# Four edits in a four-layer transformer kernel: a three-operation division, a moved key stack, a reordered accumulation, one added wait

### What does this kernel compute?

```python
# layer 1, feed-forward: the weights of the two best of 8 experts
probs = softmax(mla_out @ router_w + router_b)
topw, topi = top_k(probs, 2);  topw = topw / (topw.sum(-1, keepdims=True) + 1e-08)
combine = sum(one_hot(topi, 8) * topw[..., None], axis=-2)      # then sum_e combine_e * expert_e

# layer 2, feed-forward: a shared expert and two experts chosen by hash of the token number
shared = silu(xf @ sw1 + sb1) * (xf @ sw3 + sb3) @ sw2 + sb2
out = (shared + (y_hash0 + y_hash1) / 2) / 2

# layer 3, attention: 16 heads of 8, each with two softmax maps of 4 features
a1 = softmax(q1 @ k1.T / 2);  a2 = softmax(q2 @ k2.T / 2)
lam = exp(dot(lq1, lk1)) - exp(dot(lq2, lk2)) + 0.2
attn_output = (a1 - lam * a2) @ v * 0.8
x = x + attn_output @ Wo.T + bo
```

### What does the change do?

Four edits. In the last attention lambda is stored negated and the division is a reciprocal, one multiplication of both maps' results by it, and one multiply-add, in place of five operations; and PE's second key stack, with ACT's copy of it, moves from the second slot to the third. In the hashed mixture the second shared product comes after the hashed products. In the two-of-eight mixture POOL waits for the routing weights before its first operation.

```diff
@@ attention
-        on2 = sb("on2", [P, H // 2, vd])
+        on2 = sb("on2", [P, H // 2, 2, vd])
...
-                per = 4 if differs else 1
+                per = 2 if differs else 1
...
-                        sums = rec[:].rearrange("p (h s) -> p h s", s=2)
-                        parts = turned[:, :, 0:vd].rearrange("p (h s) c -> p h s c", s=2)
+                        parts = turned[:, :, 0:vd]
                         out = on[:, u, 64 * half:64 * half + 64].rearrange("p (h c) -> p h c", c=vd)
-                        wide = [P, H // 2, vd]
-                        c(dve.tensor_tensor(sums[:, :, 1], sums[:, :, 1], m["lam"][:, 0:1].broadcast_to([P, H // 2]), ALU.mult))
-                        c(dve.tensor_tensor(on2[:], parts[:, :, 1, :], sums[:, :, 1].unsqueeze(2).broadcast_to(wide), ALU.mult))
-                        c(dve.tensor_tensor(out, parts[:, :, 0, :], sums[:, :, 0].unsqueeze(2).broadcast_to(wide), ALU.mult))
-                        dve.tensor_tensor(out, out, on2[:], ALU.subtract).then_inc(on_done, 1)
+                        c(dve.tensor_tensor(on2[:].rearrange("p h s c -> p (h s) c"), parts, rec[:].unsqueeze(2).broadcast_to([P, H, vd]),
+                                            ALU.mult))
+                        dve.scalar_tensor_tensor(out, on2[:, :, 1, :], m["lam"][:, 0:1], on2[:, :, 0, :], ALU.mult, ALU.add)\
+                            .then_inc(on_done, 1)
...
@@ attention, ACT, step_32
                         exp(b, u, 1)
-                    if there(b, 1):
-                        k_keep(b + 1, v, 1)
                     if there(b, -1):
                         u_keep(b - 1, 1)
                     if there(b, 0):
                         exp(b, u, 2)
+                    if there(b, 1):
+                        k_keep(b + 1, v, 1)
...
@@ attention, PE, step_32
                         turn_back(b - 1, 0)
-                    if there(b, 1):
-                        k_stack(b + 1, v, 1)
                     if there(b, -1):
                         values(b - 1, v, 1)
                     if there(b, 0):
                         slot(b, u, 2)
                         less_maximum(b, 2)
+                    if there(b, 1):
+                        k_stack(b + 1, v, 1)
                     if there(b, -1):
                         turn_back(b - 1, 1)
...
@@ top_two_mixture, POOL
             def _(pool):
+                pool.wait_ge(w_ready, 1)
+
...
@@ hashed_mixture, PE
-                    for k in range(2):
+                    def shared(k, stop):
                         pe.wait_ge(hslo_ready, 2 * g + k + 1)
-                        product(y_ps[:], [w["w2"][:, k, :] for w in (w_hi, w_lo)], [hs_hi[:, k, :], hs_lo[:, k, :]], False, False)
+                        return product(y_ps[:], [w["w2"][:, k, :] for w in (w_hi, w_lo)], [hs_hi[:, k, :], hs_lo[:, k, :]], False, stop)
+
+                    shared(0, False)
                     for k in range(2):
                         pe.wait_ge(hrhi_ready, 2 * g + k + 1)
                         pe.wait_ge(hrlo_ready, 2 * g + k + 1)
                         for r in range(8):
...
-                    last_op.then_inc(y_done, 1)
+                    shared(1, True).then_inc(y_done, 1)
...
@@ load
-                dve.scalar_tensor_tensor(m["lam"][:], ls[:, 0:1], LAMBDA_INIT, ls[:, 1:2], ALU.add, ALU.subtract)
+                dve.scalar_tensor_tensor(m["lam"][:], ls[:, 1:2], -LAMBDA_INIT, ls[:, 0:1], ALU.add, ALU.subtract)
```

More of the change, by code:

```diff
@@ L1981, in step @@
                         for r in range(8):
-                            last_op = product(y_ps[:, 64 * r:64 * r + 64], [w["down"][:, HASHED[k][r], :] for w in (w_hi, w_lo)],
-                                              [hr_hi[:, k, r, :], hr_lo[:, k, r, :]], False, k == 1 and r == 7)
-                    last_op.then_inc(y_done, 1)
+                            product(y_ps[:, 64 * r:64 * r + 64], [w["down"][:, HASHED[k][r], :] for w in (w_hi, w_lo)],
+                                    [hr_hi[:, k, r, :], hr_lo[:, k, r, :]], False, False)
+                    shared(1, True).then_inc(y_done, 1)
                 over_batches(pe, step, NG)
```

### Where does the old version spend its time?

How to read it: one execution, slowest core, us unless ns; L and a number is a source line. 1 busy time by engine, 2 the same in 40 slices (tenths; PEclk the granted TensorE clock), 3 DMA queues, 4 the chain that set the end, 5 groups by cost and what they waited for, 6 DMA issues and landing times. The chain is left out here.

```text
span 1873.5 us, 66887 instructions
## 1 busy us (share of the span) xinstructions
PE 1617.2 (86%) x27248; PEld 1256.8 (67%) x27248; DVE 1250.8 (67%) x3277; ACT 1231.8 (66%) x2296; POOL 487.5 (26%) x728
## 2 busy tenths in 40 slices
PE   2999868876776999889997999978789999986998
PEld 2888747762334888657775777744477777775887
DVE  3799657756224676564456787757668888885665
ACT  1899537754223898678874666645467778772888
POOL 2111226662004222178881111122310110103000
PEclk9999869987996999989998999989989999995999
DMA  7200000000001000000000000000010000000000
GB/s 280 51 3 3 2 1 2 2 2 1 3 3 68 3 3 3 2 1 2 2 2 2 2 3 2 2 2 2 22 72 3 3 3 3 3 3 1 16 18 17
DMA packets 18831, 29.05 MB, mean 16 GB/s; under 512 B 11466, under 2 KB 15963, under 8 KB 17380
## 3 DMA queue, kind: packets, MB, share of 16 engines
q1 hardware_dynamic: 18100, 21.96, 3.4%
q10 hardware_dynamic: 432, 2.83, 0.4%
HBM read 22.68 MB, written 2.10 MB: 13 GB/s over the span
## 5 line engine op out<-in xcount | busy, mean ns | idle before, releaser
L356 DVE TENSOR_REDUCE a_mx<-a_s 128x8 f16<-128x1024 f32 x320 | 390.9, 1222 | 155.8 <-PE a_s L672 155.8
L518 ACT ACTIVATE big<-a_s 128x1024 f32<-128x1024 f32 x256 | 263.0, 1027 | 48.8 <-PE a_s L686 45.9
L238 POOL COPY a_vx<-a_v 128x128 f32<-128x128 f32 (+1 forms) x128 | 35.6, 278 | 666.0 <-issue 629.8
L686 PE MATMUL a_s<-negident,a_mx 128*128 128x128 f16 x2560 | 198.4, 221 | 0.0
L686 PEld LDWEIGHTS a_s<-negident,a_mx 128*128 128x128 f16 x2560 | 156.8, 99 | 22.1 <-issue 0.8
L672 PE MATMUL a_s<-a_kst,a_qst 32*128 32x128 f16 x2560 | 128.2, 218 | 34.6 <-ACT big L518 28.2
L1318 POOL TENSOR_TENSOR m_h_lo<-m_h,m_h_hi 128x512 f16<-128x512 f32 x128 | 147.1, 1171 | 41.2 <-PE m_z_ps L1268 32.0
L672 PEld LDWEIGHTS a_s<-a_kst,a_qst 32*128 32x128 f16 x2560 | 73.7, 93 | 104.4 <-issue 81.9
L700 PE MATMUL a_o<-big,a_vx 128*32 128x128 f32 x4096 | 139.2, 277 | 0.0
L524 ACT ACTIVATE a_u<-a_o 128x512 f32<-128x512 f32 x160 | 95.9, 599 | 58.5 <-PE a_o L700 58.5
L1211 DVE SCALAR_TENSOR_TENSOR x_all<-m_z_ps,m_wgt_s,x_all 128x128 f32<-128x128 f32 x256 | 72.2, 344 | 83.3 <-PE m_z_ps L1268 82.6
(11 more groups left out here) (356 smaller groups left out, 5224.8 us busy)
## 6 DMA issues: line engine op xcount, KB each, us to landing
pool<-in_e_w SPq DMA_DIRECT2D x2, 2048.0 KB, 10.1
ctxT<-in_ctxT ACTq DMA_DIRECT2D x1, 2048.0 KB, 9.5
x_all<-in_x SPq DMA_DIRECT2D x4, 512.0 KB, 13.0
pool<-in_m_w SPq DMA_DIRECT2D x2, 1024.0 KB, 6.1
pool<-in_z_wa SPq DMA_DIRECT2D x1, 2048.0 KB, 7.8
pool<-in_z_wb SPq DMA_DIRECT2D x1, 2048.0 KB, 12.3
out<-z_o SPq DMA_DIRECT2D x32, 64.0 KB, 1.6
mats<-in_mats SPq DMA_DIRECT2D x1, 1472.0 KB
```

The lines of the kernel that those rows point to most:

```text
L356: dve.tensor_reduce(mx[:, p % 2, :], s_ps[:, pair(p)].rearrange("p i j t -> p (i j) t"), AX.X, ALU.max).then_inc(mx_ready, 1)
L518: act.activation(pr[:, u if NH == 1 else p // 2, pair(p)], s_ps[:, pair(p)], ACT.Exp, scale=scale).then_inc(p_ready, 1)
L686: last = pe.matmul(s_ps[:, i, j, :], mx[:, p % 2, 4 * n + j:4 * n + j + 1].broadcast_to([P, P]), m["negident"][:], start=False, stop=True, ...
```

### What were the times without the change?

| | before |
|---|---|
| median of 3 runs (lowest to highest) | 1876.03 us (1875.04 to 1877.84) |
| profiled execution, its own time / its span | 1875.29 us / 1873.5 us |
| mean granted PE clock | 0.939 |
| busy PE / DVE / ACT / POOL | 86% / 67% / 66% / 26% |
| last attention, first and last `L369` (of 64, two a step) | 1383.3 and 1689.7 us |
| starts of PE's score slots in one step of it | 1499.98, 1502.77, 1505.04, 1507.66, next step 1509.94 us |
| DVE division there: `L361`, `L367`, `L368`, `L369`, `L370`, mean ns | 247, 168, 224, 224, 236 |
| hashed mixture, first and last hashed product into `s_y_ps` | 1262.1 and 1347.9 us |
| two-of-eight mixture: low parts on POOL (`L1318`), first and last | 796.8 and 978.3 us |

### What was expected?

The prediction took each of three changed stages to be bounded by a short loop between engines. Gains of some 10, about 9 and 3 us summed to 22 us, so 1854 us, expected range 1843 to 1866 us.

### Did it help?

Run time went down by 1.2%.

The changed kernel takes 1853.11 us (median of 4 runs, 1852.63 to 1854.81) against 1875.53 us (4 runs): ratio 0.9877, 95% interval 0.9865 to 0.9888, 22.4 us less. Its profiled execution took 1852.82 us, with a span of 1851.0 us.

The account below looks back on a forecast made before the run.

Parts of the forecast that it names:

- The last attention, forecast 10 us: Last attention: second key stack (0.65 us) fills PE's 0.81 us idle in the third slot; some 10 us over 32 steps.
- the forecast's 0.35 less: Last attention: gain of about 0.35 us a step, with the hand-over, once the maximum the third slot needs binds.
- The slowdown named as the strongest risk: Moved stack delays turn-back, division and maximum, 0.4 us a step; late POOL starves experts, 5 us: 1885 us; slower 0.04.
- The shorter division: Last attention: DVE's division, about 1.1 to 0.75 us twice a step, off the loop but keeps the next maximum early.
- Steps without weight pieces: Last attention: steps without weight pieces gain less than the about 0.35 us a step.
- The hashed mixture, forecast 9 us: Hashed mixture: hashed products (1.6 us) run in PE's 1.65 us wait; 1.1 us in each of eight groups, about 9 us.
- The two-of-eight mixture, forecast 3 us: Two-of-eight mixture: POOL held back, routing weights some 7 us earlier, POOL starts some 6 us later; 3 us gained.

### Why the prediction held, and which of its terms did not

**The main cause.** Two stages that each run in a short loop of engines got a shorter period, and the gain of each reached the end. In the last attention PE's own work in one slot went into idle time of the next, and a shorter division let DVE follow; in the hashed mixture a wait of 1.65 us a group for one operand was filled with products that were ready. With only the hashed order changed the kernel took 1864.5 us against 1875.4, 10.9 us less; with only the two edits of the last attention it took 1864.0 against 1876.6, 12.6 us less. The sum, 23.5, is the measured 22.4 us within the spread; POOL's wait in the two-of-eight mixture adds nothing that the whole-kernel times can show. The forecast of 1854 us met 1853.1.

**The last attention, forecast 10 us, measured 10.9 in the stage and 12.6 in the whole kernel (interval 10.5 to 16.7).** The forecast said that the second key stack stood in the slot where PE was the limit and that the next slot had idle time for it, so that the second slot would shrink until the row maximum that the third needs binds. That happened as put: in the step looked at, the slot went from 2.79 to 2.48 us (the forecast's 0.35 less is 2.44), the other three stayed at 2.28, 2.27 and 2.62. The slowdown named as the strongest risk, a late turn-back and a late maximum behind the moved stack, did not come in the changed kernel. The shorter division was put down as off the loop, but needed to keep the next maximum early. That is the part that the runs make sharper: with the stack moved and the old division the kernel took 1873.5 us, with the short division and the stack in its old place 1874.6, against 1875.4 before; neither is worth much, and together they are worth 12.6. (The division shrank from 1.10 to about 0.84 us of DVE's time; forecast 0.75.) With the old division the second slot was 0.42 us shorter, but the maximum behind the division ended later and the following slots grew by 0.26 and 0.15 us. So DVE is on the loop as soon as the stack is moved.

What the forecast did not have is that most of the 0.26 us that the slot behind the old division grew came from POOL: in 26 steps the old division's last subtraction ran beside POOL's addition and took 0.48 us, and the third slot 2.53 or 2.54; in two steps where it took 0.24 and 0.25 us the third slot took 2.30. Steps without weight pieces (parts of the weights that ACT and DVE split beside the attention) were expected to gain less. That was the wrong way round: the second slot, 2.79 us before in both kinds, now takes 2.37 us in most steps without them, 0.42 less, and 2.48 in 15 of the 16 with them, 0.31 less. So the mean gain over the 63 half steps is 10.9 us / 31.5 = 0.35 us a step, and the term came out a little larger.

**The hashed mixture, forecast 9 us, measured 11.3 in the stage and 10.9 in the whole kernel (interval 6.6 to 13.3).** The wait for the low part of the second shared product was forecast to give 1.1 us in each of eight groups; two successive groups measured 11.59 us before and 10.42 after, 1.17 less. In the stage the term was too small because it counted only the wait, not the clock. With the old order PE's granted clock fell in some groups from 1.0 to 0.5, that is from 2.4 to 1.2 GHz; such groups took up to 13.2 us. Windows of 1 us of the run with only the two attention edits, which has the old order, show it (length, busy us and instructions of each engine, PE's granted clock, DMA):

```profile
1285.00:1286.00 1.00, 0.00 (x0) 0.00 (x0) 1.00 (x1) 0.00 (x0) 0.71 (x1) 1.00 0.00 0
1286.00:1287.00 1.00, 0.68 (x2) 0.27 (x3) 1.00 (x3) 0.00 (x0) 0.00 (x0) 0.72 0.00 0
1287.00:1288.00 1.00, 1.00 (x12) 0.66 (x11) 1.00 (x5) 0.00 (x0) 0.00 (x0) 0.50 0.08 16
```

PE does nothing from 1285 to 1286, the 1.65 us wait, and the clock falls as it resumes. In none of the three profiles with the new order does it fall between the first and the last copy of the sum, and that stretch takes 72.95 to 73.0 us in them, against 84.3 to 88.3 us in the five with the old order. The Trainium skill says on its page TensorE: Matmul & The Clock Gate, section "What's actually happening", that the gate sets the clock "based on how busy the PE has been recently"; the traces agree: 0.83 in several windows of 10 us with the old order, which has the wait, and 1.00 in all of that stretch with the new. Why the clock falls in some groups of the old order and not in all, these runs do not settle.

**The two-of-eight mixture, forecast 3 us, measured 2 in the stage and 0 to 2 in the whole kernel.** The forecast's mechanism was right: the routing weights come 8.2 us earlier when POOL stays idle (forecast 7), and POOL has to make up for its late start. The step that was mis-sized is what is left of it: POOL starts 8.5 us later, not 6, and the stage takes 190.2 and 190.4 us in the two profiles with POOL's wait, against 191.1 to 192.6 in the six without. With the wait alone the kernel took 1875.4 us, the same as before, and without it the changed kernel took 1854.8 against 1853.1. What the early weights gain, DVE then waits (6.9 us) for products that POOL's late low parts hold back.

By the stages, the first two terms were 0.9 and 2.3 us too small and the third 1 too large; the errors partly cancel in the sum, and the runs' spread is about as large, so that 1854 lies within 1 us of 1853.1 is in part luck.

### What carries over to other kernels?

In a pipeline of several engines, write down the intervals between the slots of one step and what ends last at the start of each: a slot that ends on an engine's own work next to a slot with a wait on the same engine is a place to move work, and the new interval can be read from the next event that binds. Then follow the other engines through the earlier slot: the move is worth something only if their chain fits too, and if what now runs beside it does not slow it (here POOL's addition took 0.24 of 0.42 us). So two edits that measure as next to nothing one by one can be worth 12.6 us together, and testing edits only one at a time would have dropped both. In an accumulation whose order is free, put last the term whose operand is ready last; where PE's clock falls behind such a wait, as it did here, the gain can be larger than the wait (11.3 us in a stage whose waits gave 8.2).

### What did the runs show of the hardware?

DVE operations with two operands in SBUF took up to three times as long beside POOL's, and reductions did not. DVE's timeline at the start of the two-of-eight mixture in the run with all edits but POOL's wait; POOL's first operation starts at 795.42, just behind the first row's, and POOL is busy beyond the last row:

```profile
795.41 0.42 DVE L1177 TENSOR_TENSOR m_pick<-m_pick,m_t 128x256 f32<-128x256 f32 x1
795.87 1.26 DVE L1180 TENSOR_TENSOR m_wgt<-m_pick,m_t 128x256 f32<-128x256 f32 x1
797.16 1.27 DVE L1182 SCALAR_TENSOR_TENSOR m_left<-m_pick,logits 128x256 f32<-128x256 f32 x1
798.47 0.42 DVE L1173 TENSOR_REDUCE m_t<-m_left 128x32 f32<-128x256 f32 x1
```

0.42 becomes 1.26 and 1.27 us for the products of two SBUF tiles, and the reduction after them still takes 0.42. The Trainium skill, page SBUF — State Buffer, section "Who interferes with whom", says that `tensor_tensor` with both inputs in SBUF contends with GpSimd's reads and that `tensor_reduce` on trn2 never does; these rows agree. With POOL held back, the operation of 1.26 us took 0.43. The same happened where it was not looked for: with the stack moved alone, the division's last subtraction met POOL's addition in 26 steps and took 0.48 us instead of 0.236, which cost more than half of what that edit had gained (about 0.24 of 0.42 us a step).
